# Two orders of filling the sampling fields: eleven neighbouring partitions from eleven scratch rows, or every eleventh partition from one scratch row

**Profile.** The page is one execution under the profiler, slowest core; times in us unless marked ns, Lnnn a source line. Parts: engine busy times, 40 slices in busy tenths (PEclk is TensorE's granted clock), DMA queues, the critical chain, the costliest instruction groups (busy, mean ns, idle before and its releaser), DMA issues.

```text
span 654.7 us, 7398 instructions; the slowest of 8 cores (642.2 to 654.7 us)
## 1 busy us (share of the span) xinstructions
PE 485.2 (74%) x2334; PEld 309.3 (47%) x2334; DVE 336.3 (51%) x691; ACT 222.1 (34%) x449; POOL 189.0 (29%) x405
## 2 busy tenths in 40 slices
PE   0399679999259910699998887994584898489991
PEld 0343225555143300366776653541363676377781
DVE  3303557889886820776766852421242545154514
ACT  0265303434310120144445541222142465245343
POOL 1100007576442630163554630202021143111200
PEclk9999959999579965699999997996598999889996
DMA  8375503230000027544455575102656566655402
GB/s 247 99 165 138 128 0 84 71 97 9 0 3 1 13 46 93 86 86 82 76 81 88 89 99 85 29 4 53 100 85 90 88 93 95 84 102 92 145 0 103
DMA packets 17571, 51.17 MB, mean 78 GB/s; under 512 B 5836, under 2 KB 9985, under 8 KB 14978
## 3 DMA queue, kind: packets, MB, share of 16 engines
q1 hardware_dynamic: 17526, 50.62, 41.2%
HBM read 32.50 MB, written 5.69 MB: 58 GB/s over the span
## 4 chain that ended last, share of the span: by engine, by line
PE 47%; DMA 20%; SPq 11%; DVE 10%; issue 7%; ACT 4%; POOL 1%; ACTq 0%; POOLq 0%; DVEq 0%
DMA fields<-hats 14%; PE pair L1652 8%; PE pair L1664 7%; PE pair L1617 5%; PE pair L1634 5%; SPq L782 4%; PE pair L1581 4%; PE pair L1703 4%; SPq L814 4%; PE pair L1618 4%; DMA hats<-hats_x 3%; PE pair L1675 2%; SPq L795 2%; DVE fields L1394 2%; DMA k_im<-in_hat_w 1%
## 5 line engine op out<-in xcount | busy, mean ns | idle before, releaser
L1039 ACT ACTIVATE fields<-pair 128x225 f32<-128x225 f32 (+2 forms) x208 | 88.3, 430 | 180.1 <-PE pair L1652 178.9
L1703 PE MATMUL pair<-far,hat_w 119*121 119x280 f32 (+1 forms) x180 | 83.3, 465 | 86.8 <-DVE fields L1394 81.2
L1652 PE MATMUL pair<-fields,gT 121*128 121x225 f32 (+2 forms) x416 | 134.3, 407 | 2.6 <-ACT fields L1039 2.2
L1394 DVE SCALAR_TENSOR_TENSOR fields<-pair,fields 121x280 f32<-121x280 f32 (+1 forms) x180 | 83.1, 477 | 95.3 <-DMA fields<-hats 70.9
L1664 PE MATMUL pair<-fields,def_w 128*128 128x280 f32 (+2 forms) x378 | 127.0, 425 | 0.7 <-ACT fields L1039 0.7
L1703 PEld LDWEIGHTS pair<-far,hat_w 119*121 119x121 f32 x180 | 34.7, 194 | 122.9 <-DVE fields L1394 102.9
L1275 DVE SCALAR_TENSOR_TENSOR xp<-pair,gw,vp 128x448 f32<-128x448 f32 x119 | 78.4, 679 | 21.8 <-PE pair L1618 20.5
L1652 PEld LDWEIGHTS pair<-fields,gT 121*128 121x128 f32 x416 | 71.6, 196 | 16.6 <-ACT fields L1039 7.8
L1664 PEld LDWEIGHTS pair<-fields,def_w 128*128 128x128 f32 x378 | 71.3, 195 | 13.5 <-ACT fields L1039 4.9
L887 POOL TENSOR_TENSOR y_im<-y_im,xp 128x448 f32<-128x448 f32 x42 | 44.8, 1067 | 85.2 <-DVE xp L1281 81.4
L1405 DVE COPY gT<-pair 121x512 f32<-121x512 f32 (+1 forms) x60 | 36.1, 601 | 53.3 <-PE pair L1675 47.2
(11 more groups left out here) (163 smaller groups left out, 597.7 us busy)
## 6 DMA issues: line engine op xcount, KB each, us to landing
fields<-hats SPq DMA_DIRECT2D x176, 108.3 KB
fields<-hats SPq DMA_DIRECT2D x44, 173.2 KB
stage<-xp SPq DMA_DIRECT2D x48, 130.2 KB, 2.5
stage<-xp SPq DMA_DIRECT2D x72, 72.2 KB, 2.1
x<-in_x SPq DMA_DIRECT2D x2, 896.0 KB, 6.6
hats<-hats_x SPq DMA_DIRECT2D x16, 108.3 KB
out<-d_im SPq DMA_DIRECT2D x1, 1568.0 KB, 8.8
x<-in_x SPq DMA_DIRECT2D x2, 672.0 KB, 8.5
```

The costliest lines, as they stand in the source:

```text
L1039: nc.scalar.activation(to, src, ACT.Copy, scale=-1.0).then_inc(slot_read.sem, 1)
L1394: nc.vector.scalar_tensor_tensor(to, bank[BANKS["hats", q][0][0]][0:SRC, 0:columns(q // TAPS)], 0.0, to, ALU.min, ALU.mult).then_inc(p_rea ...
L1652: last = mm(bank[BANKS["sample", i, k][0][0]][:, u * n:(u + 1) * n], gT[:, j, :], s_of(i)[:, t0:t0 + nt, :, across((j,))], start=True, sto ...
L1703: mm(bank[BANKS["hats", q][0][0]][0:SRC, 0:columns(g)], hat_w[:, t % HAT_TAPS, :], far_hats(g)[:, t // HAT_TAPS], start=True, stop=True).t ...
```

**Old kernel.**

| | before |
|---|---|
| median time, us | 658.66 |
| profiled execution: its own time / span of its slowest core, us | 656.46 / 654.7 |
| spans of the 8 cores, us | 642.2 to 654.7 |
| busy share PE / DVE / ACT / POOL | 74% / 51% / 34% / 29% |
| chain of waits: PE / DMA / SyncE queue / DVE | 47% / 20% / 11% / 10% |
| of it: transfers into fields from the scratch | 14% |
| of it: transfers of the hats to the scratch | 3% |
| bytes on SyncE's queue | 50.62 MB |
| transfers scratch to fields | 176 of 108.3 KB, 44 of 173.2 KB |

**Reference program.**

```python
x = x + L0(gn(x))                          # attention block, 128 channels, 56 x 56
x = x + L1(gn(x))                          # the deformable convolution:

offset = conv3x3(x, offset_w) + offset_b   # (dy, dx) for each of 9 taps and each pixel
py, px = base_y + offset_y, base_x + offset_x
samp = sum of the 4 pixels around (py, px), weighted (1-|dy|)(1-|dx|)
out = einsum('bkhwc,ock->bohw', samp, weight)
out = relu(group_norm(out) * gamma + beta)
```

**Patch.** A loop over the 11 window rows becomes a loop over the 11 window columns. Before, transfer r reads the whole scratch region (11 rows that lie one after the other) and fills partitions r * 11 to r * 11 + 10. After, transfer c reads row c of the scratch eleven times and fills partitions c, c + 11, ..., c + 110. The number of transfers, the bytes of each, their semaphore and the bytes that end up in each partition are the same.

```diff
                 to = s_of(g).rearrange("p t r w -> p (t r w)")
-                for r in range(WIN):
-                    sp.dma_start(to[r * WIN:(r + 1) * WIN], lines_x(g).rearrange("(c n) -> c n", c=WIN)).then_inc(hats_x_in[g % FIELDS].sem, 16)
+                lines = lines_x(g).rearrange("(c n) -> c n", c=WIN)
+                for c in range(WIN):
+                    sp.dma_start(to[c:SRC:WIN], lines[c:c + 1].broadcast_to([WIN, TAPS * columns(g)])
+                                 ).then_inc(hats_x_in[g % FIELDS].sem, 16)
```

**Forecast.** From 241 us on, TensorE and the transfers that spread the hats were taken to bind in turns. 13 us at the first band plus 28 us in three stretches gave 41 us, leaving 617 us, between 592 and 650.

**After the run.** Change in run time: -5.3%.

The kernel takes 622.82 us (median of 4 runs, 620.81 to 623.90) where it took 657.41 us (4 runs, 655.46 to 658.91): a ratio of 0.9472, 95% interval 0.9432 to 0.9511. The profiled execution took 622.44 us, and its slowest core, core 7, has a span of 620.6 us (before it was core 3). Runs of any kernel in which one die ran slower at a lower granted clock are left out of every number here.

What follows compares the result with a forecast made beforehand.

Steps and rivals of the forecast that it cites:

- The mechanism, as forecast: Transfers spreading the hats: eleven neighbouring destination partitions reach few ports, holding engines at 8 GB/s each; spreading allows 19.
- First band, no engine at work: First band's 11 transfers, 1.95 MB with nothing else running: 9 us in place of 22 at 212 GB/s, 13 us less.
- the issues to stay as they were: Transfers spreading the hats: the change leaves issues alone, along with bytes and packets.
- The three stretches in which TensorE lacked work while VectorE waited for a spread: Later transfers beside other work: TensorE's idle time of 6.6, 9.8 and 11.7 us can be gained, 28 us together.
- a little more: Whole kernel: a higher granted clock could add to the gain; no size given, outside the 41 us sum.
- The rival: All spreads: eleven engines reading one scratch row collide in DRAM; 80 GB/s, 34 us longer, about 692 us; slower 0.09.

**Why the prediction was right.**

**The main cause.** The kernel became 5.3% faster (657.41 to 622.82 us) because a transfer no longer writes eleven neighbouring partitions. With the destinations alone changed, eleven different rows being read as before, the kernel took 620.1 and 620.6 us; with the source alone changed it took 663.4 us, 1.1% more than before. The rates say the same: with no engine at work the first band's transfers moved 89 GB/s before and with the source alone changed, and 160 to 165 GB/s with the full change and with the destinations alone, always at about 11 of 16 engines busy. By the packet records of all cores, a 10,080-byte packet took 0.99 to 1.06 us before and 0.53 to 0.56 us after (medians of the cores).

**The mechanism, as forecast.** The prediction argued from two rows that something shared holds the engines back, 8 GB/s each in the spread against 19 GB/s each in the loads of x over 128 partitions, and took it to be the neighbouring destinations. The runs bear that out. A step of two partitions was enough: 160 GB/s, and 625.6 us. Whether the gaps between the partitions count or the longer reach, 21 in place of 11, was not tested apart, nor how large a group of neighbours holds its packets back. The Trainium skill's page "SBUF — State Buffer", section "Door 1: The DMA port swizzle", has groups of four neighbouring partitions share a port (each together with the four that lie 32 further on); by it up to four of eleven packets met on one port before, and at most two with a step of two or eleven, and the trace agrees in direction, with 89 against 160 and 160 GB/s.

**The sizes.** The forecast was a gain of 41 us, 617 us; measured are 34.6 us, 622.8 us, inside the range. On the core that was slowest before, the 36.1 us of its span divide as follows.

- First band, no engine at work: forecast 13 us, measured 9.1. This is the term that was mis-sized. The prediction took 212 GB/s, 19 GB/s on each of 11 engines. Measured were 160 GB/s at a busy share of 0.67, 15 GB/s per engine, and the band landed 14.9 us after its first issue began (24.0 before). It also took the issues to stay as they were, and they did not: one issue with stepped partitions took 0.72 us where it had taken 0.42, and the eleven took 8.4 us, not 4.9. But 11 engines are a share of 0.69 at most, so at 0.67 they were hardly kept waiting for issues in that window; the rate of each engine is what fell short. The 10,080-byte packets of the 5-row bands took 0.53 to 0.56 us, 18 to 19 GB/s, and the 16,128-byte packets of the 8-row bands 1.14 to 1.16 us, 14 GB/s. What holds the larger ones at that rate stays open.
- The three stretches in which TensorE lacked work while VectorE waited for a spread: the forecast took TensorE's idle time, 6.6, 9.8 and 11.7 us, 28.1 together; measured are 7.8, 9.1 and 10.5 us, 27.4 together. All three lie at the other bands of 8 rows, and nothing is gained at the 5-row bands between, so the path is the one that was forecast. That the size fits is partly luck, for it is made of two amounts. VectorE's first multiply of the band comes 6.0, 7.7 and 9.0 us sooner, 22.7 together, because its waits of 5.9, 8.5 and 9.9 us shrank to 0, 0.8 and 0.9. The other 4.7 us come in the few us behind the wait, where TensorE's clock had been low; the prediction had named the clock as "a little more" outside its sum. In the 8 us behind the wait the granted clock was 0.58 to 0.73 before, a mean over the levels of 1.2 and 2.4 GHz after 4.9 to 9.7 us of waiting, and 1.00 after the change; the first matmul behind the first of these waits took 0.73 us where it takes 0.46. Two smaller amounts were not forecast, 1.7 us gained at image 1's first band and about 1.0 us lost in image 0's later bands.
- The start lay 1.2 us later on that core; it comes ahead of the first transfer that was changed.

**Why the gain stopped there.** With a ninth of the bytes in all bands but the first four, the kernel still took 617.5 to 618.1 us. So after the change the moving time of those bands' transfers costs 3 to 5 us, not clear of the noise, and behind the first bands TensorE is busy for 92% of image 1's stretch. The issues and the stores stayed in that kernel, so what they cost is not in this figure. Of VectorE's 36.5 us of waits that are left, 35.0 are for the first bands of the two images (20.7 and 14.3 us). The 108.3 KB transfers are no longer held up by the engines: eleven packets of 0.55 us one after another are 6.1 us, less than the 8.4 us of issuing them.

**The rival.** The prediction named eleven engines reading one row at once as the way to a slower kernel. The runs show a cost, but a small one: with neighbouring partitions and the repeated row the kernel was 1.1% slower (interval 0.6 to 1.7%), and 10,080-byte packets took 1.04 to 1.15 us in place of 0.99 to 1.06. With spread partitions the kernel with different rows, 620.1 and 620.6 us, lies 2 us below the full change, but the runs of the kernel before beside it were faster too: against those, both come to a ratio of 0.947. So no cost of the repeated row shows with spread partitions.

**What to carry to other kernels.**

When a transfer fills fewer partitions than a core has, compare its GB/s per busy DMA engine with that of a transfer over all 128; if it is under half, as here (8 against 19), try spreading its partitions before looking at the number of bytes. A slow transfer can cost again where a store has to queue behind it on the same engines, so the waits of the issuing queue are to be read beside those of the engines. Size such a gain stretch by stretch, by the waits that will go, and count what a slowed TensorE makes up behind them: in three stretches 22.7 us came from VectorE's shorter waits and 4.7 us from TensorE's higher granted clock. TensorE's whole idle time there, 28.1 us, came near their sum of 27.4 partly by luck. The waits do not show how fast the spread transfers will be; the first band gained 9.1 us where 13 were forecast, because the rate of the loads over 128 partitions was not reached.

**What the runs showed of the hardware.**

- An issue on SyncE's queue depends on the partitions' step: a median of 0.42 us for eleven neighbours from eleven rows, 0.35 us for eleven neighbours from one repeated row, 0.72 us for a step of eleven from either source and for a step of two from eleven rows. For 108.3 KB transfers the issue is then longer than the packet (0.55 us).
- Eleven engines reading the same 10,080 bytes at once are a little slower than eleven reading different rows: 1.04 to 1.15 us against 0.99 to 1.06 us per packet with neighbouring partitions. With every eleventh partition they are not: 0.53 to 0.56 us against 0.55 to 0.57 us.
